# Two-layer graph network: the target count moved to the front on two column tiles, and the nodes between the layers handled in three parts

## The edit

In the opening the targets and the iota row are loaded first, the zero fill of `at_starts0` reads a tile of 1,664 columns, eight times over, and is issued ahead of the constants; the fill of `at_starts1` moves behind the first loads of layer 0. The one-hots are made 16 columns at a time and without a loop, with the normalization of the nodes placed among them; the comparisons of neighbouring targets move behind the count. TensorE no longer waits for the constants before it counts, and lays even and odd columns to two tables on different columns of the array. ScalarE applies the ReLU of the node table. Eight source gathers are issued before the scatters. Between the layers the nodes are handled in parts of 8, 8 and 9 blocks, four blocks to one transpose and one matmul with a block-diagonal matrix of attention vectors (`vatt4`), and each part's tables are stored and scattered by themselves; work that needs no nodes moves ahead of them. The diff, cut to its core:

```diff
         area_e = sb("area_e", [P, 2 * J * HEADS])
-        zeros = area_a[:].rearrange("p (j c) -> p j c", c=C)
...
-        oh_hi_, oh_lo_, iota_x_ = views(area_b, [4 * 2 * A * 4, 4 * B64 * 4, B64 * 4])
+        oh_hi_, oh_lo_, iota_x_ = views(area_b, [4 * 2 * A * 8, 4 * B64 * 8, B64 * 8])
-        hist_rows = hist_rows[0:2 * A, :].rearrange("p (k n) -> p k n", k=2)
+        hist_rows = starts_[:, 0:2 * P].rearrange("p (k n) -> p k n", k=2)
...
+        thirds = (slice(0, 8), slice(8, 16), slice(16, A))
+        quads = lambda part: range(part.start // 4, -(-part.stop // 4))
...
             sp.dma_start(dst_s[:], dst_ext).then_inc(dst_in, 16)
+            sp.dma_start(iota_s, iota_b).then_inc(iota_in, 16)
             sp.dma_start(xn[:], nodes_of(x)).then_inc(x_in, 16)
+            sp.wait_ge(zero_set, 1)
+            sp.dma_start(at_starts0.rearrange("(p k n) c -> p k (n c)", p=P, k=8),
+                         zero_tile.unsqueeze(1).to_broadcast([P, 8, J * C // 8])).then_inc(zeroed, 16)
             for to, of in constants:
                 sp.dma_start(to[:] if not isinstance(to, bass.AP) else to, of).then_inc(consts, 16)
-            sp.wait_ge(zero_set, 1)
-            sp.dma_start(edges_of(at_starts0), zeros).then_inc(zeroed, 16)
-            sp.dma_start(edges_of(at_starts1), area_a[:, 0:J * HEADS].rearrange("p (j c) -> p j c", c=HEADS)).then_inc(zeroed, 16)
...
             load_starts(1)
+            sp.dma_start(at_starts1.rearrange("(p k n) c -> p k (n c)", p=P, k=J // 8),
+                         zero_f[:].unsqueeze(1).to_broadcast([P, J // 8, 2 * C])).then_inc(zeroed1, 16)
...
-            sp.wait_ge(table1_ready, 1)
-            sp.dma_start(nodes_of(node_table1), dnode).then_inc(tables1, 16)
-            sp.dma_start(nodes_of(src_table1), tab1).then_inc(tables1, 16)
+            for k, part in enumerate(thirds):
+                sp.wait_ge(table1_ready, k + 1)
+                sp.dma_start(nodes_of(src_table1)[:, part, :], tab1[:, part, :]).then_inc(tables1, 16)
+                sp.dma_start(nodes_of(node_table1)[:, part, :], dnode[:, part, :]).then_inc(tables1, 16)
...
-            pool.memset(area_a[:], 0.0).then_inc(zero_set, 1)
+            pool.memset(zero_tile, 0.0).then_inc(zero_set, 1)
...
-            pool.wait_ge(bounds_ready, 1)
-            pool.wait_ge(zeroed, 32)
-            for a in range(A):
-                pool.indirect_dma_start(at_starts0, bass.IndirectOffsetOnAxis(ap=start_i[:, a:a + 1], axis=0), grouped[:, a, :],
-                                        None, bounds_check=EP - 1, oob_is_err=False).then_inc(scattered0, 16)
-            pool.wait_ge(consts, CONSTS)
-            for j in range(J):
+            def gather_source(j):
                 c = j // TC
                 if j % TC == 0 and c >= AHEAD:
                     pool.wait_ge(src_copied, c - AHEAD + 1)
                 pool.indirect_dma_start(xs_ring[:, c % AHEAD, j % TC, :], None, node_table0,
                                         bass.IndirectOffsetOnAxis(ap=src_s[:, j:j + 1], axis=0)).then_inc(src_landed[c % AHEAD], 16)
+            pool.wait_ge(consts, CONSTS)
+            for j in range(2 * TC):
+                gather_source(j)
+            pool.wait_ge(bounds_ready, 1)
+            pool.wait_ge(zeroed, 16)
+            for a in range(A):
+                pool.indirect_dma_start(at_starts0, bass.IndirectOffsetOnAxis(ap=start_i[:, a:a + 1], axis=0), grouped[:, a, :],
+                                        None, bounds_check=EP - 1, oob_is_err=False).then_inc(scattered0, 16)
+            for j in range(2 * TC, J):
+                gather_source(j)
+            pool.wait_ge(zeroed1, 16)
             pool.wait_ge(sums0_out, 16 * G16)
             pool.wait_ge(agg_set, 1)
-            for a in range(A):
-                gather_row(agg[:, a, :], sums0, end_i[:, a:a + 1], EP - 1, ended0)
-            pool.wait_ge(tables1, 32)
+            for k, part in enumerate(thirds):
+                for a in range(part.start, part.stop):
+                    gather_row(agg[:, a, :], sums0, end_i[:, a:a + 1], EP - 1, ended0[k])
+            for k, part in enumerate(thirds):
+                pool.wait_ge(table1_ready, k + 1)
+                for a in range(part.start, part.stop):
+                    pool.indirect_dma_start(at_starts1, bass.IndirectOffsetOnAxis(ap=start_i[:, a:a + 1], axis=0), dnode[:, a, :],
+                                            None, bounds_check=EP - 1, oob_is_err=False).then_inc(scattered1, 16)
+            pool.wait_ge(tables1, 96)
             gather_row(carry_in[:, 0:HEADS], node_table1, dst_s[:, 0:1], NP - 1, carry1)
-            for a in range(A):
-                pool.indirect_dma_start(at_starts1, bass.IndirectOffsetOnAxis(ap=start_i[:, a:a + 1], axis=0), dnode[:, a, :],
-                                        None, bounds_check=EP - 1, oob_is_err=False).then_inc(scattered1, 16)
...
+            dve.wait_ge(iota_in, 16)
+            step(dve.tensor_copy(iota_x, iota_s[:, 0:B64].unsqueeze(2).to_broadcast([P, B64, 16])))
+            def onehots(n):
+                if n >= 4:
+                    dve.wait_ge(onehot_used, n - 3)
+                cols = slice(16 * n, 16 * n + 16)
+                dve.tensor_tensor(onehot_hi[:, n % 4], iota_x[:, 0:2 * A, :], hi_bf[:, cols].unsqueeze(1).to_broadcast([P, 2 * A, 16]),
+                                  ALU.is_equal).then_inc(onehot_ready, 1)
+                dve.tensor_tensor(onehot_lo[:, n % 4], iota_x, lo_bf[:, cols].unsqueeze(1).to_broadcast([P, B64, 16]),
+                                  ALU.is_equal).then_inc(onehot_ready, 1)
+            for n in range(4):
+                onehots(n)
+            dve.wait_ge(x_in, 16)
+            step(dve.reduce_sum(st[:, 0, :], xn[:], AX.X))
+            step(dve.tensor_scalar(st[:, 0, :], st[:, 0, :], -1.0 / C, None, ALU.mult))
+            step(dve.tensor_tensor(nt[:], xn[:], across(st[:, 0, :]), ALU.add))
+            step(dve.tensor_tensor(hn[:], nt[:], nt[:], ALU.mult))
+            dve.reduce_sum(st[:, 1, :], hn[:], AX.X).then_inc(var_ready, 1)
+            for n in range(4, 7):
+                onehots(n)
+            root()
+            step(dve.reciprocal(st[:, 3, :], st[:, 2, :]))
+            dve.tensor_tensor(hn[:], nt[:], across(st[:, 3, :]), ALU.mult).then_inc(scaled0, 1)
+            for n in range(7, J // 16):
+                onehots(n)
...
             dve.wait_ge(hist_done, 1)
-            dve.wait_ge(zeroed, 32)
             step(dve.memset(hist_rows, 0.0))
-            for k in range(2):
-                ins = dve.tensor_copy(hist_rows[:, k, B64 * k:B64 * k + B64], po[0:2 * A, 0:B64])
+            for half in (slice(0, 2 * A), slice(B64, B64 + 2 * A)):
+                for k in range(2):
+                    ins = dve.tensor_copy(hist_rows[half, k, B64 * k:B64 * k + B64], po[half, 0:B64])
             ins.then_inc(hist_out, 1)
...
+            dve.wait_ge(zeroed, 16)
+            step(dve.memset(x_rows[:, :, :, V_AT + 48:AGAIN], 0.0))
...
-            dve.wait_ge(ended0, 16 * A)
-            step(dve.tensor_tensor(xn[:], xn[:], agg[:], ALU.add))
...
+            def hidden_nodes(k):
+                part = thirds[k]
+                dve.wait_ge(ended0[k], 16 * (part.stop - part.start))
+                step(dve.tensor_tensor(xn[:, part, :], xn[:, part, :], agg[:, part, :], ALU.add))
+                layer_norm(hn[:, part, :], xn[:, part, :], nt[:, part, :], part)
+                dve.tensor_scalar(hn[:, part, :], hn[:, part, :], 0.0, None, ALU.max).then_inc(nodes_in, 1)
+                dve.wait_ge(nodes_in, k + 1)
+                step(dve.tensor_copy(tab1[:, part, HEADS:HEADS + C], hn[:, part, :]))
+            def node_logits(k):
+                part = thirds[k]
+                dve.wait_ge(att_done, k + 1)
+                att_ps = banks[:, 3 + k, 0:16 * (part.stop - part.start)].rearrange("p (a h) -> p a h", h=16)
+                step(dve.tensor_copy(dnode[:, part, :], att_ps[:, :, 8:16]))
+                dve.tensor_copy(tab1[:, part, 0:HEADS], att_ps[:, :, 0:8]).then_inc(table1_ready, 1)
+            hidden_nodes(0)
+            hidden_nodes(1)
+            node_logits(0)
+            hidden_nodes(2)
+            node_logits(1)
+            node_logits(2)
+            dve.wait_ge(table1_ready, 3)
...
+            act.wait_ge(scaled0, 1)
+            act.activation(grouped[:, :, 0:U], hn[:, :, 0:U], ACT.Relu)
+            act.activation(grouped[:, :, U:C].rearrange("p a (k u) -> p a k u", k=3), hn[:, :, U:C].rearrange("p a (u k) -> p a k u", k=3),
+                           ACT.Relu).then_inc(table0_ready, 1)
...
-            variance_root()
-            nodes_to_sbuf(0)
+            for k, part in enumerate(thirds):
+                variance_root(part)
+                act.wait_ge(part_turned, k + 1)
+                n = P * len(quads(part))
+                act.activation(turned_nodes[:, P * quads(part)[0]:P * quads(part)[0] + n], banks[:, k, 0:n], ACT.Copy).then_inc(part_out, 1)
```

(173 more changed lines are left out.)

7 lines of the change are left out of this document (removed).

## The program it belongs to

```python
h = maximum(layernorm(x), 0)
# layer 0: each edge's message comes from its source's and its target's features
xs, xv = features of h[src] and h[dst];  y1, y2 = harmonics(edge_vec)
w = (sqrt(2) * relu(emb @ W1 / sqrt(10)) @ W2 / 4).reshape(E, 7, 16, 8)
x = x + segment_sum(messages(xs, xv, y1, y2, w) * norm, dst)
h = maximum(layernorm(x), 0)
# layer 1: graph attention with 8 heads
xp = (h @ W_gat).reshape(n, 8, 32)
alpha = leaky_relu((xp * att_src).sum(-1)[src] + (xp * att_dst).sum(-1)[dst], 0.2)
attn = segment_softmax(alpha, dst)
g = layernorm(segment_sum(xp[src] * attn, dst).mean(heads) + bias + h) * g1 + be1
x = x + layernorm(relu(g @ w1 + b1) @ w2 + b2 + g) * g2 + be2
```

## The kernel as it stood

| what | value |
|---|---|
| time, median of 3 | 1503.41 us |
| the profiled execution: its time, its span | 1501.04 us, 1498.9 us |
| busy: TensorE, VectorE, ScalarE, GpSimd | 665.1, 1091.5, 722.4, 959.4 us |
| 23 to 73 us (count): TensorE, VectorE busy; granted clock | 49.23, 36.98 us; 1.00 |
| 73 to 130 us (scatters): TensorE, GpSimd busy; clock | 5.18, 40.08 us; 1.00 |
| 130 to 705 us (layer 0): TensorE, VectorE busy; clock | 529.16, 535.77 us; 1.00 |
| 705 to 770 us (between): TensorE, GpSimd busy; clock | 16.53, 24.94 us; 0.57 |
| 770 to 815 us (between): TensorE, GpSimd busy; clock | 2.63, 25.67 us; 0.50 |
| 815 to 1360 us (layer 1): VectorE, GpSimd busy; clock | 412.06, 398.06 us; 0.50 |

### One profiled run, no edit

How to read it: one execution, slowest core, us unless ns; L and a number is a source line. 1 busy time by engine, 2 the same in 40 slices (tenths; PEclk the granted TensorE clock), 3 DMA queues, 4 the chain that set the end, 5 groups by cost and what they waited for, 6 DMA issues and landing times.

```text
span 1498.9 us, 13832 instructions
## 1 busy us (share of the span) xinstructions
PE 665.1 (44%) x4227; PEld 307.8 (21%) x4227; DVE 1091.5 (73%) x1195; ACT 722.4 (48%) x1165; POOL 959.4 (64%) x944
## 2 busy tenths in 40 slices
PE   3905899999999999997030000000000000000375
PEld 3901333333333333332030000000000000000273
DVE  7633899999999999998030478877777787784442
ACT  0003555555555555553010167667677776666021
POOL 3077777777777777770617777777777777751600
PEclk9999999999999999999555555555555555555585
DMA  8001111111111111110011124333444433334300
GB/s 299 11 11 38 32 43 39 38 44 37 38 45 37 44 40 44 38 31 24 18 20 53 18 79 137 110 116 132 139 139 139 139 128 105 125 134 182 86 10 11
DMA packets 62813, 110.65 MB, mean 74 GB/s; under 512 B 34993, under 2 KB 50205, under 8 KB 59034
## 3 DMA queue, kind: packets, MB, share of 16 engines
q1 hardware_dynamic: 32362, 88.15, 16.2%
q0 software_dynamic: 30384, 21.69, 8.4%
HBM read 34.44 MB, written 75.45 MB: 73 GB/s over the span
## 4 chain that ended last, share of the span: by engine, by line
POOL 30%; PE 25%; issue 20%; DVE 17%; ACT 4%; DMA 2%; SPq 1%; POOLq 0%; DVEq 0%; ACTq 0%
POOL area_b L372 25%; PE banks L1087 9%; DVE area_b L548 6%; PE banks L1097 4%; PE banks L1050 3%; PE banks L1067 2%; DVE area_b L527 2%; DVE area_a L574 1%; POOL at_starts L350 1%; DVE area_b L704 1%; POOL agg L342 1%; POOL at_starts L366 1%; ACT area_a L985 1%; DVE area_b L529 1%; ACT area_a L827 1%
## 5 line engine op out<-in xcount | busy, mean ns | idle before, releaser
L357 POOL DMA_INDIRECT area_a<-node_table,src_s x416 | 439.6, 1057 | 126.8 <-issue 119.5
L372 POOL DMA_INDIRECT area_b<-src_table,src_s x416 | 398.1, 957 | 126.8 <-issue 126.8
L548 DVE TENSOR_TENSOR area_b<-banks,area_b 128x1024 f32<-128x1024 f32 x312 | 370.3, 1214 | 19.6 <-PE banks L1087 16.2
L1087 PE MATMUL banks<-area_b 32*128 32x512 f32 x1248 | 289.9, 652 | 18.7 <-DVE area_b L548 13.7
L1159 PE MATMUL banks<-ident_s,chain_area 128*8 128x128 f32 x1 | 0.4, 376 | 595.1 <-DVE chain_area L717 595.1
L704 DVE TENSOR_TENSOR_SCAN area_b<-banks,area_b 128x1122 f32<-128x1122 f32 x104 | 250.6, 2469 | 0.1
L985 ACT ACTIVATE area_a<-area_b 128x2112 f32<-128x2112 f32 x52 | 203.7, 3920 | 0.0
L1097 PE MATMUL banks<-area_b 128*32 128x512 f32 x1248 | 166.8, 608 | 0.0
L962 ACT ACTIVATE banks<-area_e 128x1056 f32<-128x1056 f32 x104 | 106.9, 1043 | 59.7 <-DVE area_b L704 59.6
L1087 PEld LDWEIGHTS banks<-area_b 32*128 32x128 f32 x1248 | 93.8, 186 | 151.5 <-DVE area_b L548 51.5
L693 DVE TENSOR_TENSOR area_b<-banks,area_e 128x4096 f32<-128x4096 f32 x26 | 115.0, 4423 | 13.6 <-ACT area_a L985 12.2
(11 more groups left out here) (214 smaller groups left out, 1161.1 us busy)
## 6 DMA issues: line engine op xcount, KB each, us to landing
sums<-area_a SPq DMA_DIRECT2D x26, 2176.0 KB, 6.9
at_starts<-area_a SPq DMA_DIRECT2D x1, 6656.0 KB, 21.6
area_a<-node_table,src_s POOLq DMA_INDIRECT x416, 2.4
area_a<-at_starts SPq DMA_DIRECT2D x26, 256.0 KB, 2.8
sums<-area_a SPq DMA_DIRECT2D x26, 256.0 KB, 2.0
area_b<-src_table,src_s POOLq DMA_INDIRECT x416
area_b<-emb SPq DMA_DIRECT2D x104, 20.0 KB
at_starts<-area_a SPq DMA_DIRECT2D x1, 1664.0 KB, 25.4
```

Of the source, the lines that this page charges most:

```text
L357: pool.indirect_dma_start(xs_ring[:, c % AHEAD, j % TC, :], None, node_table0, bass.IndirectOffsetOnAxis(ap=src_s[:, j:j + 1], axis=0)).th ...
L372: pool.indirect_dma_start(rows1[:, g % SLOTS, j % 16, :], None, src_table1, bass.IndirectOffsetOnAxis(ap=src_s[:, j:j + 1], axis=0)).then_ ...
L548: dve.tensor_tensor(prod[:, c % 4, ORDER[o]], rep[:, n % 2], hid[:, c % 2, :].unsqueeze(1).to_broadcast([P, 2, CE]), ALU.mult).then_inc(pr ...
L1087: ins = pe.matmul(rep[:, n % 2, k, :], w_u[rows, slot, :], x_t[rows, c % 2, :], start=True, stop=True)
```

## Forecast, written ahead of the run

One chain, overlapped by nothing, was taken to set the time before the first layer's products and between the layers; 34 + 31 = 65 us off 1503.4 gives 1438 us. Predicted 1440 us, range 1428 to 1456.

## On the chip

The kernel now needs 4.4% less time.

| | before | after |
|---|---|---|
| time, median (range) | 1503.35 us (1499.33 to 1505.26, 4 runs) | 1436.77 us (1433.28 to 1438.70, 4 runs) |
| the profiled execution: time, span | 1501.04, 1498.9 us | 1436.38, 1434.6 us |
| count of targets on TensorE, from first to last column | 23.10 to 72.28 us | 7.02 to 40.84 us |
| first scatter of the opening | 78.04 us | 51.46 us |
| first product of layer 0 | 133.04 us | 98.66 us |

The ratio is 0.9559, with a 95% interval from 0.9538 to 0.9579: 66.6 us less. The last rows of the table say where the span's 64.3 us lie: 34.4 us are gained by the first product and kept through layer 0, another 32.0 us between the layers (66.3 at the first source gather, less 34.4), 1.1 us in layer 1, and 3.1 us are lost behind it.

The account below looks back on a forecast made before the run.

Parts of the forecast that it names:

- 34 and 31 us: Savings forecast for the opening (34 us) and for the stretch between the layers (31 us).
- The count: Opening: counting starts at about 9 us, VectorE sets the pace if column tiles overlap, done at 44 instead of 72 us.
- tiles that do not overlap: Opening: without overlap of the two column tiles, counting lasts until about 59 us, giving back 15 us: 1453 us.
- The scatters: Opening: the scatters start at 50 instead of 78 us, 28 us saved.
- the eight early gathers: Opening: eight gathers run before the scatters, so sources no longer hold up the first products: another 6 us.
- constants that land late: Opening: constants landing late behind the zero fill would cost less than the 15 us of tiles not overlapping.
- Between the layers: GpSimd's 34 us between gathers and scatters: in parts, scatters follow the last gather at once, about 33 us, net 31 us.
- waiting on the last part: Between the layers: a little waiting for the last part lowers the saving from about 33 to 31 us.
- layer 0 at half clock: First layer, 529 us of TensorE work: left at half clock by the shorter count, some 1900 us; slower overall 0.02.

## Looking back

### Why the prediction was right

**The main cause.** Two stretches in which one engine's chain ran alone became shorter: the first product of layer 0 came at 98.66 instead of 133.04 us (34.4 us), and between the layers the gap on GpSimd from the last gather of sums to the first scatter of logits fell from 34.3 to 0.3 us, of which 32.0 us reached layer 1's first source gather. Forecast were 34 and 31 us and 1440 us in all; measured were 1436.77 us. Some of the terms within these two sums were off and made up for each other; they follow.

**The count.** The prediction let the count of targets start at about 9 us and, if the two column tiles overlap, end at 44 us at VectorE's pace. It ran from 7.02 to 40.84 us, at 68 ns a column. The tiles' share has a run of its own: with all count matmuls on one tile they took 119.6 ns each, much as before the change (118 ns), the count ended 16 us later, the first product came 14.0 us later, and the kernel took 1451.98 us; the prediction had put tiles that do not overlap at 1453 us. In that same kernel the first product still came 20.3 us earlier than before the change: its scatters started 13.7 us earlier, and the way from the first scatter to the first product, with the early gathers done, was 6.7 us shorter. What the early start, the larger sets of columns and the moved normalization each give of the 13.7 us was not run apart. With two tables on the same columns of the array the matmuls stayed at 119.6 ns and the kernel took 1453.08 us, so it is the place in the array that counts, not the place of the sums. The Trainium skill says in "TensorEngine Tiling (Array Packing)", Key Properties: "Different tiles can execute LdWeights and Matmul in parallel". The traces agree: in the kernel after, on two tiles, the two matmuls of a pair start at most 19 ns apart, and with each matmul given twice they took 60.4 ns each, against 119.6 ns on one tile.

**The scatters.** Here one step missed, and other errors hid it. The prediction had the scatters start at 50 us with nothing ahead of them but the bounds (each node's first and last edge), and credited the eight early gathers with 6 us on top. The count ended 3 us sooner than forecast and the bounds were ready at 47.02 us, yet the scatters started at 51.46 us. The gathers stood in front of them, waiting in turn for the node table, whose store was issued at 26.74 us behind the loads of the constants and which its first reader could use at 37.46 us. With the gathers put back behind the scatters, the scatters started at 47.80 us, the first product came at 102.74 us, and the kernel took 1441.00 us. So the gathers shorten the way from the first scatter to the first product by 7.7 us (54.9 to 47.2) and cost 3.7 us ahead of it: 4.1 us net, not 6. The prediction did name constants that land late, as a small loss outside the sum; what came late was the table issued behind them. That the opening gave 34.4 us where 34 were forecast is in part luck: the scatters started 26.6 us sooner and not 28, and the way behind them became 7.8 us shorter than before the change and not 6.

**Between the layers.** The prediction said that the gap held normalization, turning, logits and two table stores, and that parts would close it. With the nodes in one part the gap was 16.9 us and the time 1452.96 us; with the scatters also behind the stored tables, as before, the gap was 25.4 us and the time 1461.30 us. So of the 34 us the parts give 16.6, the release ahead of the stores (with the one-row gather moved behind the scatters) 8.5, and the rest, by subtraction, the denser transposes and logits with the work moved ahead, 8.9. Counted from the first gather of sums to layer 1's first source gather the three are 16.1, 7.1 and 8.8 us, 32.0 in all. The prediction took 33 us less 2 for waiting on the last part. There was no such wait: that part's logits were ready 12 us before their turn. The 2.0 us that did not arrive have another cause, which the prediction did not name: the one-row gather, 1.35 us from its start to the next gather's, only moved from the gap to behind the scatters, and the gathers and scatters themselves took 0.7 us more. So this allowance had the right size by luck.

**The clock.** The rival, layer 0 at half clock after the shorter count, did not happen: the trace has TensorE at full clock (2.4 GHz) from 111.6 to 674.8 us, 563.2 us long, and before the change from 147.1 to 710.3 us, as long. Ahead of these stretches neither trace has a clock record, and there the profile's views say 1.00; so the 1.00 in the table of the kernel before for the count and the scatters is no granted clock that was recorded. In the first 13 us of layer 0 the matmuls were slower than behind them. The kernel after, from 95 to 111.5 us and from 112 to 130 us (line, engine, operation, shapes, count, busy us, mean ns, idle before):

```profile
L1140 PE MATMUL banks<-area_b 32*128 32x512 f32 x28 | 11.7, 1111 | 0.0
```

```profile
L1140 PE MATMUL banks<-area_b 32*128 32x512 f32 x42 | 9.2, 637 | 0.1
```

Before the change the same matmuls took 1126 and 640 ns on the two sides of 147.1 us, so both kernels paid this alike.

**What was not foreseen** is 3.1 us lost behind layer 1 in the profiled execution. Most of it lies in the last two matrix products: in the stretch from 1397.60 to 1420.00 us TensorE was busy for 21.67 us at a granted clock of 0.52, in the stretch that matches it before the change 19.19 us at 0.58. Busy times in those two stretches, of the kernel after and then of the kernel before:

```profile
1397.60:1420.00 22.40, 21.67 (x63) 13.79 (x61) 0.62 (x1) 4.49 (x7) 0.00 (x0) 0.52 0.00 0
```

```profile
1464.40:1486.80 22.40, 19.19 (x63) 12.35 (x61) 3.00 (x4) 4.49 (x7) 0.00 (x0) 0.58 0.00 0
```

The program is the same there in all the kernels. From the first gather behind layer 1 to the end, five of the eight profiled executions took 104.4 to 104.7 us: the kernel before, and those with one column tile, with the gathers put back, with one part, and with the stored tables. The other three took 107.8 us: the kernel after, and those with two tables on the same columns and with each count matmul twice. In the matching 22.4 us these three had a granted clock of 0.52 and TensorE busy for 21.67 to 21.70 us, the five 0.56 to 0.58 and 18.28 to 19.19 us. So the loss goes with the clock of the execution and not with the change; what made the clock differ there the runs do not show.

### What to carry to other kernels

A stretch with one engine's chain and nothing beside it is worth nearly its full length: look for the wait of the engine that paces the next stage (34.3 us of GpSimd here, of which 32.0 us were gained), and cut the work in front of it into parts that flow under its own instructions. When work is moved to the front of an in-order queue, count what it now holds up: eight gathers that saved 7.7 us stood in front of scatters that could have started 3.7 us earlier. Small matmuls of 50 columns can run side by side on two halves of the array's columns, 119.6 to 60.4 ns here, but then the engine that feeds them (68 ns) sets the pace.

### What the runs showed of the hardware

Weight loads and matmuls of 50 columns came as pairs every 119.6 ns on one column tile, whether neighbours added to the same place or to two; it was 118 ns before the change, where the one-hot columns lay 8 and not 16 elements apart. On two column tiles, on the same 128 rows, two such pairs ran side by side, each tile still at about 120 ns: 60.4 ns a matmul. The Trainium skill, in "TensorE: Matmul & The Clock Gate", section "The mechanism", says that a weight load overlaps matmuls in flight only when the row group differs. No run here shows whether that holds: the rows were the same, and the doubled pace needs only that the tiles work at the same time. In the kernel with each count matmul given twice the granted clock changed level during the count, and the pace stayed: 115 matmuls in 6.70 us at full clock and 116 in 6.70 us at half. On one tile no run has a clock record during the count.
